# The mean's term of the second norm's input added by TensorE in the out banks, and two branches placed inside the MLP

## What was changed

The product that spreads `wg_sum` goes. In its place TensorE makes a bank of minus the means of y, spread over the partitions (a product of `y_sum` and of the last y with a constant of -1/2048), ScalarE copies it into a free tile, and TensorE adds its product with `wg_sum` to both out banks; x1 is then the out bank times 1/std times the gate, plus `x_beta`, with no shift row. The product that spreads `wb_sum` moves behind the state's product, and VectorE's multiplication of it behind the last y. ScalarE fetches the table of Sqrt earlier, and GpSimd splits one more piece of weights before it adds `wb_sum` to the residual. The second gate's steps begin in group 9 of the MLP instead of 10. SyncE's branch moves in front of the stores of the output, VectorE's into the MLP's group 13.

```diff
-GA_AT, GB_AT = 3 * KT - 1, 3 * KT - 2
+GA_AT, GB_AT = 3 * KT - 1, 2 * KT + 1
 HALVES = (slice(0, E // 2), slice(E // 2, E))
...
         mean_w = sb("mean_w", [P, 2])
+        minus_mean_w = sb("minus_mean_w", [P, P])
         eps_col = sb("eps_col", [P, 1])
...
         x_beta = xin[:, HALO // P:, :]
-        shift_row = xn[:, OC, :]
+        minus_means = c_dec[(PAIRS - 2) % 2]
         x_out = xn[:, 0:OC, :]
...
                 load_after_split(m)
+            place_carried(sp, "sp", carried)
             for c in range(OC):
...
                     sp.dma_start(out[c * P:(c + 1) * P, part], x1[:, c, part]).then_inc(out_stored, 16)
-            place_carried(sp, "sp", carried)
             sp.wait_ge(out_stored, 16 * sum(len(parts) for parts in OUT_PARTS))
...
             nc.gpsimd.memset(cc_wide[:], 0.0).then_inc(consts_made, 1)
+            nc.gpsimd.memset(minus_mean_w[:], -1.0 / INNER).then_inc(consts_made, 1)
             for t in (wg_sum, wb_sum, y_sum, yy_sum, *state, state_in):
...
                     decayed_c(nxt)
+                split_low(m, 2)
                 if nxt is None:
...
                             .then_inc(xbeta_ready, 1)
-                split_low(m, 2)
                 if nxt is not None:
...
                     nc.gpsimd.tensor_tensor(yy_sum[:], yy_sum[:], y_sq[i][:], ALU.add).then_inc(ystats_done, 1)
-                if nxt is None:
-
-                    pool.wait_ge(shift_made, 1)
-                    pool.wait_ge(xbeta_ready, OC)
-                    nc.gpsimd.tensor_tensor(x_beta[:, 1, :], x_beta[:, 1, :], shift_row, ALU.add).then_inc(xbeta_ready, 1)
                 split_low(m, 3)
...
                     split_high(m, 3)
+                    fetch_table(ACT.Sqrt)
                 if nxt is not None:
...
-            fetch_table(ACT.Sqrt)
+            act.wait_ge(mrow_psum, 1)
+            act.wait_ge(y_psum, PAIRS - 1)
+            nc.scalar.copy(minus_means[:], ps[0][:, 0:OWN]).then_inc(mrow_ready, 1)
             act.wait_ge(yvar_ready, 1)
             nc.scalar.activation(yv[:, 1, :], yv[:, 2, :], ACT.Sqrt, bias=eps_col[:]).then_inc(ystd_ready, 1)
-            act.wait_ge(yshift_ready, 1)
-            act.wait_ge(s1_ready, 1)
-            act.wait_ge(xnT_psum, KT)
-            nc.scalar.activation(shift_row, wg_sum[:], ACT.Copy, scale=yv[:, 1, 1:2]).then_inc(shift_made, 1)
...
-            def inverse_root(link, var, std, r, t):
+            def inverse_root(link, var, std, r, t, done=None):
...
                 link(nc.vector.scalar_tensor_tensor(t, t, -0.5, var, ALU.mult, ALU.mult))
-                link(nc.vector.scalar_tensor_tensor(r, t, 1.5, r, ALU.add, ALU.mult))
+                last = nc.vector.scalar_tensor_tensor(r, t, 1.5, r, ALU.add, ALU.mult)
+                if done is None:
+                    link(last)
+                else:
+                    last.then_inc(*done)
...
                                                            ALU.mult, ALU.add).then_inc(state_step, 1)
-                if nxt is None:
-
-                    dve.wait_ge(gate_step, GATE_STEPS)
-                    for n, (row, bank, done) in enumerate(((wb_sum, ps[1], s2_ready), (wg_sum, ps[0], s1_ready))):
-                        dve.wait_ge(wsums_psum, n + 1)
-                        nc.vector.tensor_tensor(row[:], bank[:], gate_a[:], ALU.mult).then_inc(done, 1)
                 if nxt is not None:
...
                         .then_inc(y_ready, 1)
+                    if nxt is None:
+
+                        dve.wait_ge(gate_step, GATE_STEPS)
+                        dve.wait_ge(wsums_psum, 1)
+                        nc.vector.tensor_tensor(wb_sum[:], ps[1][:], gate_a[:], ALU.mult).then_inc(s2_ready, 1)
                     dve.wait_ge(y_ready, u + 1)
...
             dve.wait_ge(ystd_ready, 1)
-            inverse_root(link, yv[:, 0, :], yv[:, 1, :], yv[:, 2, :], yv[:, 3, :])
-
-            nc.vector.scalar_tensor_tensor(yv[:, 1, :], mean, -1.0, yv[:, 2, :], ALU.mult, ALU.mult)\
-                .then_inc(yshift_ready, 1)
-            dve.wait_ge(out_psum, PAIRS)
+            inverse_root(link, yv[:, 0, :], yv[:, 1, :], yv[:, 2, :], yv[:, 3, :], (yrstd_ready, 1))
+            dve.wait_ge(yrstd_ready, 1)
             for c in range(OC):
+                dve.wait_ge(shifted_psum, c + 1)
                 nc.vector.scalar_tensor_tensor(t_row[:, c, :], ps[6 + c][:], yv[:, 2, c:c + 1], gate_a[:],
                                                ALU.mult, ALU.mult).then_inc(gated, 1)
-                if c == 0:
-
-                    dve.wait_ge(yshift_ready, 1)
-                    dve.wait_ge(s1_ready, 1)
-                    dve.wait_ge(xbeta_ready, 1)
-                    nc.vector.scalar_tensor_tensor(x_beta[:, c, :], wg_sum[:], yv[:, 1, c:c + 1], x_beta[:, c, :],
-                                                   ALU.mult, ALU.add).then_inc(shifted, 1)
                 dve.wait_ge(gated, c + 1)
-                dve.wait_ge(*((shifted, 1) if c == 0 else (xbeta_ready, OC + 1)))
+                dve.wait_ge(xbeta_ready, c + 1)
                 nc.vector.tensor_tensor(x1[:, c, :], t_row[:, c, :], x_beta[:, c, :], ALU.add).then_inc(x1_ready, 1)
...
                     nc.vector.tensor_tensor(b2_row[:], b2_row[:], gate_b[:], ALU.mult).then_inc(gb2_ready, 1)
+                    place_carried(dve, "dve", carried)
             for c in range(OC):
...
                         .then_inc(rows_out, 1)
-            place_carried(dve, "dve", carried)
...
                                              start=c == 0, stop=False, skip_group_check=True)
-                if nxt is None:
-
-                    pe.wait_ge(wsums_step, 2 * PAIRS)
-                    pe.wait_ge(cT_ready, PAIRS)
-                    pe.wait_ge(gate_ready, PAIRS)
-                    nc.tensor.matmul(ps[1][:], lhsT=ones[:], rhs=wb_sum[:], start=True, stop=True).then_inc(wsums_psum, 1)
-                    nc.tensor.matmul(ps[0][:], lhsT=ones[:], rhs=wg_sum[:], start=True, stop=True).then_inc(wsums_psum, 1)
                 if nxt is not None:
...
-
+                    pe.wait_ge(cT_ready, PAIRS)
+                    pe.wait_ge(gate_ready, PAIRS)
+                    pe.wait_ge(wsums_step, 2 * PAIRS)
+                    nc.tensor.matmul(ps[1][:], lhsT=ones[:], rhs=wb_sum[:], start=True, stop=True).then_inc(wsums_psum, 1)
                     pe.wait_ge(ystats_done, 2 * (PAIRS - 1))
+                    pe.wait_ge(consts_made, 9)
+                    nc.tensor.matmul(ps[0][:, 0:OWN], lhsT=minus_mean_w[:], rhs=y_sum[:], start=True, stop=False)
                     y_means(y_sum, yy_sum, True)
...
                     y_means(y_raw[i], None, False)
+                    nc.tensor.matmul(ps[0][:, 0:OWN], lhsT=minus_mean_w[:], rhs=y_raw[i][:], start=False, stop=True)\
+                        .then_inc(mrow_psum, 1)
                 if cur is not None:
...
                     for c, part in enumerate(chunks):
-                        ins = nc.tensor.matmul(ps[6 + c][:], lhsT=y_lo[i][:, part], rhs=o_hi[i][:], start=False,
-                                               stop=u == PAIRS - 1)
+                        ins = nc.tensor.matmul(ps[6 + c][:], lhsT=y_lo[i][:, part], rhs=o_hi[i][:], start=False, stop=False)
+                        if nxt is None:
+                            pe.wait_ge(mrow_ready, 1)
+                            nc.tensor.matmul(ps[6 + c][:], lhsT=minus_means[:, part], rhs=wg_sum[:], start=False,
+                                             stop=True).then_inc(shifted_psum, 1)
                     ins.then_inc(out_psum, 1)
...
                 if g < 2:
-                    pe.wait_ge(s1_ready, 1)
+                    pe.wait_ge(mrow_ready, 1)
                     pe.wait_ge(s2_ready, 1)
```

More of the change, by code:

```diff
@@ L211, in adaln_block @@
         out_psum = sem("out_psum")
-        wsums_psum, s1_ready, s2_ready, xbeta_ready = \
-            sem("wsums_psum"), sem("s1_ready"), sem("s2_ready"), sem("xbeta_ready")
+        wsums_psum, mrow_psum, mrow_ready, s2_ready, xbeta_ready = \
+            (sem(n) for n in ("wsums_psum", "mrow_psum", "mrow_ready", "s2_ready", "xbeta_ready"))
+        shifted_psum = sem("shifted_psum")
         ystat_psum, ystat_read, yvar_ready, ystd_ready = \
             sem("ystat_psum"), sem("ystat_read"), sem("yvar_ready"), sem("ystd_ready")
-        yshift_ready, shift_made = sem("yshift_ready"), sem("shift_made")
+        yrstd_ready = sem("yrstd_ready")
         tables_ready = sem("tables_ready")
-        shifted, gated, x1_ready, gb2_ready, xout_ready = \
-            sem("shifted"), sem("gated"), sem("x1_ready"), sem("gb2_ready"), sem("xout_ready")
+        gated, x1_ready, gb2_ready, xout_ready = \
+            sem("gated"), sem("x1_ready"), sem("gb2_ready"), sem("xout_ready")
         gate_step, gb_psum = sem("gate_step"), sem("gb_psum")
```

## The computation

```python
mod = (silu(c) @ wmod)                        # sa, ca, ga, sb, cb, gb; 512 each
ga, gb = sign(g) * max(|g|, 0.25)             # both gates
h = layernorm(x) * (1 + ca) + sa
x_t, z_t, b_t, c_t, a_log = split(h @ W_in.T) # 32 heads, 64 x 64 states
states = states * exp(-exp(a_log)) + x_t b_t  # scan over the tokens
y = (states . c_t + x_t * D) * silu(z_t)      # 2048 columns
y = (y - mean(y)) * rsqrt(var(y) + eps) * gamma + beta
x = x + ga * (y @ W_out.T)
h = layernorm(x) * (1 + cb) + sb
x = x + gb * (gelu(h @ proj1.T + b1) @ proj2.T + b2)
```

## Where the time went without the edit

| | |
|---|---|
| time, median of 3 runs | 284.9 us (284.74 to 285.55) |
| the profiled execution's own time | 283.43 us |
| its span, slowest core (all cores) | 281.5 us (279.5 to 281.5) |
| mean granted TensorE clock by core | 0.969 to 0.985 |
| busy share on core 3: PE, DVE, POOL, ACT | 95%, 75%, 62%, 53% |
| PE's share of the chain of waits | 84% |
| SyncE's wait for the last store to land | 1.5 us |

### Profiler output for the unedited kernel

The page is one execution under the profiler, slowest core; times in us unless marked ns, Lnnn a source line. Parts: engine busy times, 40 slices in busy tenths (PEclk is TensorE's granted clock), DMA queues, the critical chain, the costliest instruction groups (busy, mean ns, idle before and its releaser), DMA issues.

```text
span 281.5 us, 6163 instructions; the slowest of 8 cores (279.5 to 281.5 us)
## 1 busy us (share of the span) xinstructions
PE 267.6 (95%) x2062; PEld 236.8 (84%) x2062; DVE 211.6 (75%) x456; ACT 150.5 (53%) x334; POOL 173.3 (62%) x158
## 2 busy tenths in 40 slices
PE   6988999999999999999999999999998989999990
PEld 6554998989989899889898998998968979898870
DVE  5719688888988878889679798887877856775643
ACT  4416655656556455555564555545644357675620
POOL 7017698595695875966858759578596235444130
PEclk9999999999999999999999999999996699999997
DMA  6998167927336974274862443846524202655002
GB/s 161 213 298 305 38 180 224 335 72 219 142 86 179 269 151 160 70 221 143 234 224 72 156 160 79 256 108 112 149 54 100 74 2 79 192 182 147 1 3 83
DMA packets 15253, 41.76 MB, mean 148 GB/s; under 512 B 1840, under 2 KB 6128, under 8 KB 12912
## 3 DMA queue, kind: packets, MB, share of 16 engines
q1 hardware_dynamic: 15216, 41.30, 50.4%
HBM read 40.74 MB, written 0.56 MB: 147 GB/s over the span
## 4 chain that ended last, share of the span: by engine, by line
PE 84%; DVE 5%; DMA 4%; issue 2%; SPq 1%; POOL 1%; ACT 1%; DVEq 0%; ACTq 0%; POOLq 0%
PE bank L1193 17%; PE bank L1195 15%; PE bank L1194 15%; DMA w_mod_sb<-w_mod_dram 4%; PE bank L1372 4%; PE bank L1438 3%; PE bank L1445 3%; PE bank L1439 3%; PE bank L1564 2%; PE bank L1392 2%; PE bank L1559 2%; PE bank L1561 2%; PE bank L1409 2%; PE bank L1200 2%; PE bank L1385 2%
## 5 line engine op out<-in xcount | busy, mean ns | idle before, releaser
L476 POOL TENSOR_TENSOR w_lo<-w_raw,w_hi 128x512 fp32r<-128x512 f32 x84 | 119.3, 1436 | 34.4 <-ACT w_hi L562 33.5
L1193 PE MATMUL bank<-hT_hi,w_hi 128*128 128x256 f32 x312 | 92.5, 296 | 0.6 <-POOL w_lo L476 0.6
L1195 PE MATMUL bank<-hT_hi,w_lo 128*128 128x256 f32 x312 | 88.2, 283 | 0.0
L1194 PE MATMUL bank<-hT_lo,w_hi 128*128 128x256 f32 x312 | 88.1, 282 | 0.0
L1193 PEld LDWEIGHTS bank<-hT_hi,w_hi 128*128 128x128 f32 x312 | 59.5, 191 | 5.8 <-issue 2.6
L1194 PEld LDWEIGHTS bank<-hT_lo,w_hi 128*128 128x128 f32 x312 | 59.5, 191 | 0.6
L1195 PEld LDWEIGHTS bank<-hT_hi,w_lo 128*128 128x128 f32 x312 | 59.4, 190 | 0.0
L562 ACT CAST w_hi<-w_raw 128x512 fp32r<-128x512 f32 x96 | 58.4, 618 | 1.7 <-PE bank L1564 1.3
L492 POOL TENSOR_TENSOR c_dec<-cT,e_cum 128x256 f32<-128x256 f32 x16 | 14.1, 879 | 46.0 <-ACT cT L640 44.7
L967 DVE SCALAR_TENSOR_TENSOR wb_sum<-o_raw,col,wb_sum 128x512 f32<-128x512 f32 x16 | 21.6, 1349 | 0.5
L843 DVE TENSOR_TENSOR w_lo<-w_raw,w_hi 128x512 fp32r<-128x512 f32 x12 | 14.4, 1201 | 8.2 <-ACT w_hi L562 8.2
(11 more groups left out here) (197 smaller groups left out, 556.0 us busy)
## 6 DMA issues: line engine op xcount, KB each, us to landing
w_raw<-w_blocks_dram SPq DMA_DIRECT2D x14, 1024.0 KB, 6.1
w_raw<-w_blocks_dram SPq DMA_DIRECT2D x16, 512.0 KB, 4.7
o_raw<-w_out_dram SPq DMA_DIRECT2D x16, 256.0 KB, 5.1
w_mod_sb<-w_mod_dram SPq DMA_DIRECT2D x4, 1024.0 KB, 9.1
cum_b<-cum_rows_scratch SPq DMA_DIRECT2D x30, 128.0 KB, 7.7
w_mod_sb<-w_mod_dram SPq DMA_DIRECT2D x8, 256.0 KB, 8.9
w_raw<-w_blocks_dram SPq DMA_DIRECT2D x8, 256.0 KB, 8.0
xin<-x_dram SPq DMA_DIRECT2D x3, 256.0 KB, 4.4
```

The costliest lines, as they stand in the source:

```text
L476: nc.gpsimd.tensor_tensor(w_lo[m % 2][:, part], w_raw[m % 2][:, part], w_hi[m % 2][:, part].bitcast(F32), ALU.subtract).then_inc(wlo_pool, 1)
L1193: nc.tensor.matmul(bank, lhsT=hi_l, rhs=hi_r, start=start, stop=False)
L1194: nc.tensor.matmul(bank, lhsT=hi_l, rhs=lo_r, start=False, stop=False)
L1195: return nc.tensor.matmul(bank, lhsT=lo_l, rhs=hi_r, start=False, stop=stop)
```

## A guess before measuring

Behind the last pair TensorE and VectorE alternate, TensorE's clock deciding which is last; on core 3 TensorE's queue was late. 284.9 - 1.1 (that stretch) - 0.5 (the end) gives 283.3 us, range 281.7 to 285.6 us.

## Measured

Run time went down by 1.0%.

The changed kernel takes 282.45 us (median of 4 runs, 282.12 to 282.69) against 284.82 us before in the same session, 2.4 us less. The ratio is estimated at 0.9899, 95% interval 0.9870 to 0.9928; the two medians alone give 0.9917, inside that interval. The profiled execution of before (283.43 us) was faster than all its timed runs, so that one is set beside the other by stretches of the trace and not by spans.

The account below looks back on a forecast made before the run.

Parts of the forecast that it names:

- 1.1 us from the stretch behind the last pair: Behind the last pair: 1.1 us saved, taken as the mean of 2.4 us at full clock and a fraction of a microsecond either way.
- 2.4 us saved at the full clock: Behind the last pair: last normalized row and warm products' end both near 222.1, in place of 224.46 and 224.9.
- the forecast's better case: Behind the last pair: TensorE keeps its full clock throughout, and 2.4 us is saved.
- The last y comes 1.4 us earlier: Behind the last pair: two ones-products, 1.92 us, leave the front of the state's product, so last y is ready 1.4 us earlier.
- TensorE's own queue is late: Behind the last pair, core 3 before: at 1.2 GHz, warm products ended at 224.9, last normalized row was ready at 224.46.
- The case for a slower kernel: A core stays at 1.2 GHz through the shift products; second norm starts 2 us later, 286.4 us; chance of slower 0.16.
- 0.5 us at the end of the MLP: MLP's end: gate steps one group earlier, GpSimd's additions end before the last y_lo, 0.43 us instead of 1.10; 0.5 us saved.
- The branches cost nothing: End of kernel: early branches counted as nothing, since SyncE still waited 1.5 us for the last store behind its own.

## Afterwards

### Why the forecast held, and which of its terms were mis-sized

The forecast was 283.3 us, faster, with 1.1 us from the stretch behind the last pair and 0.5 us from the end of the MLP. Measured were 282.45 us, 2.4 us less than before. With one part put back at a time, in a later session, the kernel took 283.50 us (the mean's term and the order of its products), 283.40 us (the second gate's steps) and 282.55 us (the two branches): 1.05, 0.95 and 0.1 us more. By their ratios to the kernel before in each session it is 1.3, 0.6 and 0.1 us. Each ratio is known to about 0.9 us only, so the times don't size the parts; the stretches of the trace do, with 0.9 to 1.4 us, 0.66 us and nothing certain.

**The main cause of the measured gain is that the mean's term in the out banks takes the shift rows away from VectorE, ScalarE and GpSimd.** From the first reading of the out bank to the second norm's statistics the kernel before took 4.68 us and the changed one 2.79 us (core 3). With the order of the products alone and the shift rows kept, this took 4.67 us, the stretch from the last pair's mixing products to the second norm's transposes was 17.6 us against 17.0 to 17.4 us without the order, and the time was 284.5 us; with the mean's term the stretch was 16.05 us. The earlier table of Sqrt and the moved split of weights, which came with it, were not tried alone.

**"2.4 us saved at the full clock" failed.** The forecast had the second norm's rows and TensorE's warm products done at the same time behind the last pair, with 2.4 us saved, if the clock stayed up. This was the mis-sized term. TensorE did stay at 2.4 GHz on all cores from 209 to 222 us, so the forecast's better case came true, and still only 0.9 to 1.4 us were saved. What the forecast left out is a collision. In the changed order GpSimd's two additions of the beta row to the residual run while the last statistics are read (212.38 to 215.08 us on core 3, the statistics at 213.69), and the two small VectorE operations behind them, a square of the mean and a subtraction on 128x2 numbers, end only with GpSimd's instructions: 1.22 and 1.20 us in place of 0.26 and 0.16. With these additions cut to one column, which leaves out the beta term in the others, the two operations took 0.24 and 0.16 us, the stretch fell by another 2.0 us to 14.06 us, where TensorE's own queue set it, and the time to 279.6 us. The 1.1 us that went into the sum were meant as a mean between two clocks. That they came near the 1.2 us by which the stretch fell in the mean of the cores is luck: the clock stayed up, and the collision took the rest.

The Trainium skill, "SBUF — State Buffer", section "Who interferes with whom", states that a VectorE instruction with two SBUF inputs contends with a GpSimd instruction that reads SBUF, and that the port pair which the two share is an exclusive lock. This case's trace agrees: the two operations end within 0.03 us of the GpSimd instructions, while the copy out of PSUM just ahead of them took 0.17 us beside the same additions.

**"The last y comes 1.4 us earlier" held, and was worth little.** It came 1.2 us earlier (3.35 in place of 4.57 us after the mixing products on core 3), the statistics 0.9 us, and the collision with GpSimd took 1.9 us back. With the one remaining ones-product put back in front of the state's product, y came as early (3.36 us) and the stretch was 0.4 us shorter, not longer.

**"TensorE's own queue is late" held for four of eight cores before.** The forecast had TensorE's warm products, slowed by the clock, end behind the last normalized row. It was read from one core. On those four TensorE had no wait in front of the transposes, and the lower clock made the stretch 17.4 us; on the two cores that kept 2.4 GHz, it was 17.0 us, and TensorE waited for VectorE, 4.25 us on core 0. So of the 1.4 us that the four saved, 0.45 us go with the clock, and the rest with VectorE's chain. The case for a slower kernel, the products of the mean's term with `wg_sum` at 1.2 GHz, did not come up in the trace.

**"0.5 us at the end of the MLP" held, a little larger.** The second gate's steps one group earlier let GpSimd's additions end before the last y_lo; the out products became 0.66 us shorter in place of the 0.5 us forecast, and were 44.03 us long again with the steps put back.

**"The branches cost nothing" held, as far as the time shows.** With both put back behind the stores the kernel took 282.55 us, against 282.45 us. VectorE's end of the block then came 2.3 to 2.8 us after its last row, but SyncE's wait for the last store ended as late or later on every core. The Trainium skill, "Runtime: NRT & Kernel Launch", section "Instruction fetch mechanics", calls a taken branch to a page that isn't loaded a stall. The 2.3 to 2.8 us would fit such a stall; that the page wasn't loaded is not shown.

Open: the stretches sum to about 1.9 of the 2.4 us. The end of the span after the last out product varies from 4.7 to 6.4 us over the cores of the changed kernel, from 6.1 to 6.5 before, from 4.9 to 7.4 with the branches put back, and from 5.9 to 6.9 with the branches early and only the second gate's steps put back, so the early branches don't explain it; what lets the last store land 1.9 us or 3.7 us after its issue was not tried.

### What to carry to other kernels

When work moves earlier, look at what the shared engines do at the new time: a VectorE operation of 0.2 us can cost the length of a GpSimd instruction beside it, so the last small operations of a chain belong where GpSimd is idle. Take a chain's length from several cores before calling one engine the bound. And put a product whose result is wanted later into a gap of TensorE's queue, not behind the gap: here this made the stretch 0.4 us shorter, though the time didn't show it.

### What the runs showed that was not expected

VectorE operations on two numbers per partition took 1.2 us in place of 0.2 us, until the GpSimd instruction beside them ended. With the ones-product put back in front of the state's product, even a TENSOR_SCALAR with one tile as input took 1.19 us beside a GpSimd split, in place of 0.17 us.

TensorE's clock was also low behind idle time. With the order of the products alone and the shift rows kept, core 3 had no matmul from 219 to 224 us, and the stretch after it ran at 0.50 (windows: stretch, length, busy time by engine, granted clock, DMA):

```profile
219.00:224.00 5.00, 0.00 (x0) 0.00 (x1) 4.72 (x17) 2.02 (x4) 0.89 (x1) 0.92 0.33 105
224.50:228.50 4.00, 4.00 (x20) 4.00 (x19) 3.04 (x6) 1.62 (x4) 1.37 (x2) 0.50 0.00 0
```

The changed kernel has this in a smaller form on two of its cores. On core 2, the slowest of the profiled execution, the transposes came after a wait of 1.98 us and the stretch behind ran at 0.50:

```profile
222.00:224.50 2.50, 0.52 (x5) 0.36 (x4) 2.19 (x13) 2.28 (x4) 0.00 (x0) 0.97 0.00 0
224.50:227.50 3.00, 3.00 (x16) 3.00 (x15) 1.96 (x5) 1.62 (x4) 0.28 (x1) 0.50 0.00 0
```

From the first transpose to the MLP's first out product that core took 6.83 us, against 6.27 us on the cores whose clock stayed up: the warm products had ended at 222.2, and the clock was low after the gap that they left. The other six cores had the same gap of 2.0 us and kept the clock, so what decides stays open.
